# Attention chunks: rows normalised once instead of twice, and GpSimd's scales moved ahead of its scatters

**Profile.** How to read it: one execution, slowest core, us unless ns; L and a number is a source line. 1 busy time by engine, 2 the same in 40 slices (tenths; PEclk the granted TensorE clock), 3 DMA queues, 4 the chain that set the end, 5 groups by cost and what they waited for, 6 DMA issues and landing times. The chain is left out here.

```text
span 4169.4 us, 69953 instructions
## 1 busy us (share of the span) xinstructions
PE 3876.4 (93%) x19212; PEld 2887.9 (69%) x19213; DVE 3632.0 (87%) x6958; ACT 2802.3 (67%) x4602; POOL 2351.2 (56%) x1949
## 2 busy tenths in 40 slices
PE   6999999999999999999999968888888699999998
PEld 4666666666666666666666646776777588888887
DVE  7999999999999999999999948888888566666665
ACT  5777777777777777777777746666667244454444
POOL 2555555455565545555554556776667555565555
PEclk8889888888898888889888889999999699999999
DMA  2222122122221222222122222222222455555555
GB/s 71 46 48 48 43 40 54 44 50 48 47 45 40 54 44 52 47 49 44 39 53 44 47 50 97 83 86 80 84 84 81 133 96 85 95 105 94 87 94 86
DMA packets 198463, 272.59 MB, mean 65 GB/s; under 512 B 23377, under 2 KB 143058, under 8 KB 198354
## 3 DMA queue, kind: packets, MB, share of 16 engines
q0 software_dynamic: 94432, 130.60, 17.9%
q1 hardware_dynamic: 100480, 138.48, 12.1%
q10 hardware_dynamic: 3442, 2.21, 0.2%
HBM read 121.07 MB, written 150.14 MB: 65 GB/s over the span
## 5 line engine op out<-in xcount | busy, mean ns | idle before, releaser
L618 PE MATMUL pj<-xt,win 128*128 128x512 f32 x3144 | 937.3, 458 | 49.1 <-DVE xt L793 28.4
L618 PEld LDWEIGHTS pj<-xt,win 128*128 128x128 f32 x3144 | 685.7, 222 | 276.5 <-issue 53.5
L2016 POOL DMA_INDIRECT out<-e_y,e_to x272 | 472.3, 1736 | 365.8 <-ACT e_y L2122 306.1
L806 DVE SCALAR_TENSOR_TENSOR uc<-pj,convw,uc 128x511 f32<-128x511 f32 (+2 forms) x780 | 516.8, 728 | 4.6 <-ACT uc L411 4.6
L326 POOL TENSOR_TENSOR wk<-v,uc 128x512 f32<-128x512 f32 x260 | 347.4, 1336 | 280.9 <-DVE v L854 280.2
L666 PE MATMUL po<-yz,wout 128*128 128x512 f32 x1024 | 456.6, 599 | 0.0
L301 POOL TENSOR_TENSOR r<-r,neg_half 128x4 f32<-128x4 f32 x64 | 77.7, 1214 | 666.2 <-ACT r L387 666.2
L2067 PE MATMUL e_p<-e_w,e_a 128*128 128x256 f32 x3264 | 415.8, 284 | 0.8 <-DVE e_a L2177 0.8
L2067 PEld LDWEIGHTS e_p<-e_w,e_a 128*128 128x128 f32 x3264 | 393.4, 188 | 11.0 <-DVE e_a L2177 2.2
L2055 PE MATMUL e_p<-e_xt,e_w 128*128 128x512 f32 x1632 | 395.1, 397 | 4.1 <-DVE e_xt L2169 2.4
L666 PEld LDWEIGHTS po<-yz,wout 128*128 128x128 f32 x1024 | 189.3, 190 | 262.8 <-issue 262.8
(11 more groups left out here) (244 smaller groups left out, 8849.5 us busy)
## 6 DMA issues: line engine op xcount, KB each, us to landing
e_x<-expert_in SPq DMA_DIRECT2D x138, 260.0 KB, 2.6
bb<-bc SPq DMA_DIRECT2D x65, 512.0 KB, 6.0
h_rows<-fb POOLq DMA_DIRECT2D x64, 512.0 KB, 7.1
h_rows<-h0c SPq DMA_DIRECT2D x32, 512.0 KB, 6.3
a_h<-h_rows SPq DMA_DIRECT2D x128, 128.0 KB
out<-a_bs SPq DMA_DIRECT2D x128, 128.0 KB
bc<-xd SPq DMA_DIRECT2D x65, 128.0 KB, 2.3
e_w1s<-in_moe_w POOLq DMA_DIRECT2D x9, 512.0 KB, 5.6
```

Source lines behind the costliest of these rows:

```text
L618: i = mm(pj[m][:], win[d][wp][:, k, c:c + P], xt[xp][:, k, :], start=(k == 0 and n == 0), stop=(k == KD - 1 and n == 2))
L806: stt(uc[d][:, m, to], pj[m][:, of], convw[d][:, m, tap:tap + 1], uc[d][:, m, to], ALU.mult, ALU.add).then_inc(S["cv"], 1)
L2016: pool.indirect_dma_start(out=out, out_offset=bass.IndirectOffsetOnAxis(ap=to[n][:, j:j + 1].bitcast(U32), axis=0), in_=y[n][:, j, :], in_ ...
```

**Old kernel.**

- median of 3 runs: 4176.53 us (4160.9 to 4176.98)
- profiled execution: 4170.99 us, span 4169.4 us
- TensorE busy: 3876.4 us (93%)
- VectorE busy: 3632.0 us (87%)
- ScalarE busy: 2802.3 us (67%)
- GpSimd busy: 2351.2 us (56%)

**Computes.**

```python
h = h + _L0_ffn_ref(_layernorm(h), ...)          # hidden_states = _layernorm(h)

def _L0_ffn_ref(hidden_states, ...):
    ln1 = _layer_norm(hidden_states, ln1_weight, ln1_bias)    # eps 1e-5 both times
    qkv = jnp.einsum('sbh,oh->sbo', ln1, qkv_weight)
    ...                                          # causal attention over 32 positions, 16 heads, 4 groups
    proj = jnp.einsum('sbh,oh->sbo', ao, proj_weight)
    h1 = hidden_states + proj
    ln2 = _layer_norm(h1, ln2_weight, ln2_bias)
    logits = x @ router_weight                   # top 2 of 8 experts, rows sent to the experts
    ...
    return h1 + moe_out
```

**Change tried.**

`fi` is no longer made, nor the copies of the mean and of r1 that it needed. GpSimd computes `step` = (v(1 + eps) + eps^2) x r2 x r1, which is r1/r2, and the projection's addition becomes `core` x `step` + projection, one instruction a tile. `core` lives until that addition, so it has three buffers in turn. On GpSimd the scales (with two more small multiplications) now stand ahead of all scatters of the slot; the first two scatters follow behind them.

```diff
+CORES = 3
...
-        mean = sb("a_mean", [P, NCH * TT])
-        r1 = sb("a_r1", [P, NCH * TT])
-        core = sb("a_core", [P, TT, DM])
+        root = sb("a_root", [P, TT])
+        step = sb("a_step", [P, NCH * TT])
+        core = [sb(f"a_core{i}", [P, TT, DM]) for i in range(CORES)]
...
             def scales1(c):
...
                 pool.tensor_tensor(rs1[:], ve[:], nh[:].unsqueeze(1).to_broadcast([P, 2, TT]), ALU.pow
                                    ).then_inc(S["rq1"], 1)
+                pool.wait_ge(S["rq1"], 3 * c + 3)
+                pool.tensor_tensor(root[:], ve[:, 1, :], rs1[:, 1, :], ALU.mult).then_inc(S["root_ok"], 1)
+                pool.wait_ge(S["root_ok"], c + 1)
+                pool.tensor_tensor(step[:, c * TT:(c + 1) * TT], root[:], rs1[:, 0, :], ALU.mult
+                                   ).then_inc(S["step_ok"], 1)
...
                 normalise(c)
-                if c >= 2:
-                    send(c - 2, (0,))
                 if c + 2 < NCH:
                     scales1(c + 2)
                 if c >= 2:
-                    send(c - 2, (1, 2))
+                    send(c - 2, (0, 1, 2))
...
             def normalise(c):
                 dve.wait_ge(S["st1"], 2 * c + 2)
-                cols = bass.ds(c * TT, TT)
-                nc.vector.tensor_copy(mean[:, cols], mv[:, :, 0])
                 dve.wait_ge(S["rq1"], 3 * c + 3)
-                nc.vector.tensor_copy(r1[:, cols], rs1[:, 0, :])
-                after(dve, "t1_ps", KD * c)
+                after(dve, "t1_ps", KD * (c - CORES + 1))
                 for j in range(TT):
-                    ts(core[:, j, :], h1[c % RING][:, j, :], mv[:, j, 0:1], rs1[:, 1, j:j + 1], ALU.subtract, ALU.mult
+                    ts(core[c % CORES][:, j, :], h1[c % RING][:, j, :], mv[:, j, 0:1], rs1[:, 1, j:j + 1], ALU.subtract, ALU.mult
                        ).then_inc(S["core_ok"], 1)
...
-            def first_input(c):
-
-                cols = c * TT
-                for j in range(TT):
-                    ts(fi[:, j, :], h1[c % RING][:, j, :], mean[:, bass.ds(cols + j, 1)], r1[:, bass.ds(cols + j, 1)],
-                       ALU.subtract, ALU.mult).then_inc(S["fi_ok"], 1)
-
             def add_projection(c):
 
+                dve.wait_ge(S["core_ok"], TT * (c + 1))
+                dve.wait_ge(S["step_ok"], c + 1)
                 for n, i in enumerate((1, 0)):
                     dve.wait_ge(S["pr_ps"], 2 * c + n + 1)
-                    dve.wait_ge(S["fi_ok"], TT * (c + 1))
                     after(dve, "bs_ok", c)
-                    tt(hh[:, 2 * i:2 * i + 2, :], A[i][:].rearrange("p (j e) -> p j e", j=2),
-                       fi[:, 2 * i:2 * i + 2, :], ALU.add).then_inc(S["hh_ok"], 1)
+                    for j in (2 * i, 2 * i + 1):
+                        last = stt(hh[:, j, :], core[c % CORES][:, j, :], step[:, c * TT + j:c * TT + j + 1],
+                                   A[i][:, (j % 2) * DM:(j % 2 + 1) * DM], ALU.mult, ALU.add)
+                    last.then_inc(S["hh_ok"], 1)
...
-                first_input(c)
```

More of the change, by code:

```diff
@@ L1048, in attention_stage @@
         ao = sb("a_ao", [P, 2, SEQ])
-        fi = sb("a_fi", [P, TT, DM])
         hh = sb("a_hh", [P, TT, DM])
@@ L1098, in attention_stage @@
         B = [ctx.enter_context(nc.psum_tensor(f"a_pb{i}", [P, SEQ], F32)) for i in range(4)]
-        names = """c0 ld_w ld_h0 ld_h1 ld_h2 ld_h3 st1 rq1 core_ok t1_ps lt_ok qk_ps qk_ok v_ps v_ok s_ps mx_ok
-          sub_ok ex_ok su_ok rc_ok p_ok pt_ps pt_ok av_ps ao_ok pr_ps fi_ok hh_ok bs_ok st2 ve2 rr2 x2_ok t2_ps x2t_ok
+        names = """c0 ld_w ld_h0 ld_h1 ld_h2 ld_h3 st1 rq1 core_ok root_ok step_ok t1_ps lt_ok qk_ps qk_ok v_ps v_ok s_ps mx_ok
+          sub_ok ex_ok su_ok rc_ok p_ok pt_ps pt_ok av_ps ao_ok pr_ps hh_ok bs_ok st2 ve2 rr2 x2_ok t2_ps x2t_ok
           lg_ps lg_ok st_b rt rk_ps od_ok scat ld_e tab tot_ok seq counted few_ok kept_ps plan_ok zst hi_ok low_ok""".split()
@@ L1475, in turn1 @@
                     for j in range(TT):
-                        i = nc.tensor.transpose(B[k][:, j * P:(j + 1) * P], core[:, j, k * P:(k + 1) * P], ident[:])
+                        i = nc.tensor.transpose(B[k][:, j * P:(j + 1) * P], core[c % CORES][:, j, k * P:(k + 1) * P], ident[:])
                     i.then_inc(S["t1_ps"], 1)
```

**Effect.** The kernel after takes 4104.5 us (median of 4 runs, 4103.8 to 4107.8); the kernel before, run beside it, 4171.5 us (4160.9 to 4177.0).

A forecast was written before the change was run, and what follows sets the result against it. VectorE and TensorE were taken to bound attention's slot in turn, TensorE alone after the change; 30 slots x 1.8 us = 54 us, less 8 us, gave 4176.5 - 46 = 4130 us, range 4112 to 4154.

The forecast's parts named there:

- VectorE's round is held up by GpSimd's two scatters ahead of the scales.: Attention, VectorE: it waits 1.19 us a slot for GpSimd's scales, behind 2.35 us of scatters; the new order removes that wait.
- Leaving out `fi` and two copies takes 1.65 us off VectorE, the longer addition puts 0.4 back.: Attention, VectorE per slot: `a_fi` saves 1.4 us, two copies 0.25, four addition instructions add 0.4; its round becomes 22.2 us.
- After the change TensorE sets the slot at 22.9 us, and only its 1.8 us of waiting can be had.: Attention, TensorE: its own 22.9 us bounds the 24.7 us slot; 30 slots x 1.8 us of waiting gives 54 us.
- 8 us are lost again, to more half clock at a TensorE that waits less, and to GpSimd's scales behind six scatters.: Attention: a deduction of 8 us from the gain, for TensorE's clock and GpSimd's second scales together, leaving 46 us.
- slot in three: Attention: one slot in three was said to take 26.3 us, with the granted clock at 0.94.
- To the other side: TensorE never waits, its clock falls to the first stage's 0.89 in all of attention, some 4195 us.: Attention: slots become over 25.5 us and late scatters hold up the second scales, about 4195 us; slower had chance 0.03.
- The number of slots was taken as 30: Attention: TensorE's 1.8 us of waiting was counted in 30 slots, 54 us.

**Why the time fell by more than was forecast.**

The main cause: in attention TensorE had waited about 2 us in each slot for `core`, because GpSimd computed the scales of `core` behind two scatters while VectorE made `fi` beside it. With both gone TensorE never waits for `core`, and a slot of 24.7 us became one of 22.7: 28 slots x 1.98 us = 55.4 us. Most of the rest, which was not forecast as a gain, is TensorE's clock. Before, seven of the 28 slots had a spell at half clock (granted clock 0.50 for 3.4 us), together 11.6 us; after, none has one outside a single pause between scatters. The slots around that pause lost 1.7 us less, and about 0.8 us come from slots that were a little long. That is 69.5 us for the 28 slots; the attention stage reaches them 0.9 us later and the stage behind it takes 1.9 us longer, which leaves the 67 us.

- *VectorE's round is held up by GpSimd's two scatters ahead of the scales.* Right. With the order on GpSimd alone changed the kernel took 4119.1 us, 51.7 less, and the slot was 23.3 us. The wait shown as 1.19 us was worth 1.4 us a slot, 39 us; 11.6 of the 51.7 are the half-clock spells, which had gone with it, and 3.3 a pause that cost less.
- *Leaving out `fi` and two copies takes 1.65 us off VectorE, the longer addition puts 0.4 back.* The sizes held: the four additions take 1.65 us without a wait between them, where the two took 1.27. But it shortens the slot by more than 0.24 us only if the scales are early. With `fi` left out and the scatters still ahead, VectorE waited 2.58 us for the scales in place of 1.19, the slot was 24.47 us and the time 4157.0 us.
- *After the change TensorE sets the slot at 22.9 us, and only its 1.8 us of waiting can be had.* Right, and a little small: the slot is 22.7 us. In the kernel after, two VectorE instructions of the removed kind put back (0.7 us a slot) cost 1.6 us in all (4106.1 us); 14 transposes added for TensorE (1.53 us a slot) cost 39 (4143.6 us). The 1.82 us that the trace shows as TensorE's wait understated it, as it begins at the modelled end of the last matmul: from the start of the projection to the transposes it is 5.55 us before and 3.56 after, 1.99 less. The Trainium skill, "Perfetto Trace Analysis", section "Summary: the profiler window per engine type", says that the end reported for TensorE is an estimate; the difference of 0.17 us here agrees with it.
- *8 us are lost again, to more half clock at a TensorE that waits less, and to GpSimd's scales behind six scatters.* This is the step that failed, and the sign was wrong. I read the slots of 26.3 us, at a granted clock of 0.94, as a price of a busy TensorE. They came with its waits. With 14 transposes added in the kernel before, run in TensorE's wait for `core`, ordinary slots stayed at 24.7 us, all seven of the long ones went back to that length, the 28 slots took 11.3 us less, and the clock was 1.00 on both sides of the pause; the kernel took 4164.6 us against 4170.7. In place of 8 us lost, the clock gave 11.6 us. (They were also fewer than the "slot in three" of the forecast: seven of 28.) The 55.4 us of the slots and the 11.6 of the clock, taken from the 4171.5 us measured beside the new kernel, give 4104.5 us; that this is the measured time to the tenth is chance, as the smaller gains and losses (2.5 us and 2.8 us) cancel. GpSimd's six scatters cost nothing in ordinary slots: the second scales end about 1 us before VectorE uses them. The pause fell among them, and even that cost less than before (6.8 us against 8.5).
- *To the other side: TensorE never waits, its clock falls to the first stage's 0.89 in all of attention, some 4195 us.* This did not come. TensorE never waits for `core` now, and the clock was 1.00 from 2500 to 2837 us and from 2867 to 3139. The 4195 us did not follow from its own terms either: 30 slots of 25.5 us in place of 24.7 would add 24 us to 4176.5, which is about 4200.

That pause, first in the kernel before, then in the kernel after (timeline):

```profile
2872.67 0.96 POOL L1278 DMA_INDIRECT expert_in<-a_xs,a_idx  x1 [6.16 <-issue]
...
2877.64 1.97 PE L1476 MATMUL a_pb<-ident,a_core 128*128 128x128 f32 x8 [7.63 <-DVE a_core L1662]
```

```profile
2834.39 1.07 POOL L1283 DMA_INDIRECT expert_in<-a_xs,a_idx  x1 [0.52 <-issue]
2841.66 0.96 POOL L1283 DMA_INDIRECT expert_in<-a_xs,a_idx  x1 [6.21 <-issue]
...
2849.11 1.44 DVE L1722 TENSOR_SCALAR a_xs<-a_hh,a_mv,a_rr 128x256 f32<-128x256 f32 x4 [5.03 <-POOL a_rr L1260]
...
2850.61 1.97 PE L1556 MATMUL a_pa<-ident,a_xs 128*128 128x128 f32 x8 [3.84 <-DVE a_xs L1722]
```

Before, it fell between the two scatters ahead of the first scales; now it falls ahead of the second ones. It was moved and not removed. In the traces of all seven kernels of this case it stands at the same place in the count, between the 113th and the 114th of the 256 scatters (6.1 to 6.6 us), and a shorter one (3.3 to 3.7 us) stands another 113 scatters on, ahead of the 227th. So it follows the number of scatters and not the time or the order around them; why was not looked into. Part of what it costs is again half clock: 10.2 us at 0.50 around it before, 6.8 us after. In the kernel after with 14 more transposes for TensorE the clock stayed at 1.00 there and its slot was 3.8 us longer than its neighbours, not 6.8.

The number of slots was taken as 30 where 28 have the full pattern; with the wait 0.2 us too small the two errors nearly cancel, by luck (54 forecast, 55.4 measured). Part of the distance is also the base: I started from 4176.5 us, and the runs of before beside the new kernel gave 4171.5.

How TensorE's waits bring the spells is only partly settled. The clock had only two levels in every spell, full (2.4 GHz) and half (1.2 GHz, shown as 0.50). The Trainium skill, "TensorE: Matmul & The Clock Gate", section "What's actually happening", says that the gate follows how busy TensorE has been recently, and knows these two states; the kernel before with transposes put into TensorE's wait agrees, as its clock stayed at 1.00. But no single wait decides: before, nearly all slots had a wait of 1.8 to 2.1 us for `core`, and a quarter of them a spell. With waits of 1.2 us (`fi` alone left out) six spells were in the trace, the pause's among them, against eight; with 0.4 to 0.7 us (the order alone) only the pause's; and in the kernel after with two VectorE instructions put back, where TensorE waits only 0.3 us in every other slot, two ordinary slots had one. Nor is it always the wait for `core`: those two spells, and four of those with `fi` alone left out, began 1.5 to 1.8 us after a wait of 0.3 us for softmax results, in the middle of the slot. Each is one trace, so the small numbers prove little.

**What to carry to other kernels.**

Two delays that run side by side ahead of the same instruction, work of the engine itself and a chain on another engine, don't add up: removing only the shorter one mostly lengthens the wait for the other (here 1.4 us of `fi` became 1.4 us more waiting). Put the short computation that others wait for ahead of the long issue work of its engine, and then look for the next engine's round, since it caps the gain. And where slots of the same program differ in length, look at the granted clock inside the long ones and at what TensorE did just before: a wait removed may be worth more than itself.

**What was not expected of the hardware.**

- More TensorE work made the kernel faster: 14 more transposes in each of 30 slots, 4164.6 us against 4170.7 (ratio 0.9983, 0.9973 to 0.9992), because the clock stayed at 1.00 on both sides of the pause.
- In the kernel before, a half-clock spell in an ordinary slot lasted 3.4 us and cost 1.6 to 1.8 us, and it began not in the wait for `core` but 0.7 to 1.6 us after its end.
- The pause of 6 us between two scatters of GpSimd came after the 113th of 256 scatters in all seven kernels, and a shorter one after the 226th.
- The four VectorE instructions that make `core` (128x256 each) took 1.55 us in the kernel before, where one of them takes 0.58 us and the others 0.40, and 1.37 us with only the order on GpSimd changed. The wait ahead of them is not the reason: with `fi` alone left out they took 1.38 us straight behind a wait of 2.58. The cause stays open.
